# Attention on one core: row sums from pairs of probability tiles added on GpSimd, and their inverse spread by DMA

### Which function is being tuned?

```python
qw = splat_weights(q)                      # exp(-distance to 16 centres), per head
kw = splat_weights(k)
logits = jnp.einsum('bihs,bjhs->bijh', qw, kw) / temp
attn = jax.nn.softmax(logits, axis=2)
out = jnp.einsum('bijh,bjhd->bihd', attn, v).reshape(b, t, d)
return out @ out_w.T
```

### Which lines change?

- Probabilities stand in a ring of four instead of two. GpSimd adds the tiles of slots 2b and 2b+1 into a new buffer, and PE multiplies ones with it once, behind the mix of slot 2b+3. ScalarE waits for that addition before it overwrites either tile.
- The two spreading matmuls are gone. Eight transfers per group copy the inverse sums to the partitions that need them, and GpSimd, not VectorE, multiplies them with the mixed values.
- The second maximum of a slot stands ahead of the mix in four slots (5, 11, 17, 23) instead of behind the first in five; maxima otherwise stand behind the sums, or behind the mix in the slot ahead of such a slot.
- All eight weight turns are in the last pair; ScalarE makes the high part and VectorE the low part straight from PSUM.
- The semaphores of an earlier stage (codes) are cleared and freed when it ends, and the constants for the spreading matmuls are no longer made.

```diff
@@ -984,120 +985,158 @@
     blocks = mixer_hi.shape[2]
     depth = width // (2 * pairs)
     key_starts = [min(THIRD * c, n_nodes - THIRD) // 2 * 2 for c in range(3)]
-    slots = pairs * 3 * tiles
+    per_pair = 3 * tiles
+    groups = 3 * pairs
+    slots = groups * tiles
     maxima = 3 * tiles
+    twice = (5, 11, 17, 23)
+    turn_at = 26
+    weights_at = (3, 5, 7, 9, 14, 16, 18, 20)
 
     def sides(s):
 
-        p, n = divmod(s, 3 * tiles)
-        steps = []
-        if n % tiles == 2 and s >= tiles:
-            steps.append(("spread", s // tiles - 1))
+        p, n = divmod(s, per_pair)
+        early, middle, late = [], [], []
         if p + 1 < pairs:
-            if n < 25:
-                first = n + n // 5
-                steps += [("max", p * maxima + m) for m in range(first, first + (2 if n % 5 == 4 else 1))]
-            if n == 26:
-                steps.append(("turn", p))
-        if n in ((25, 28) if p + 1 < pairs else (4, 7)):
-            steps.append(("weights", 2 * p + (n > 25 or n == 7)))
-        return steps
+            m = p * maxima + n + sum(d < n for d in twice)
+            if n in twice:
+                early.append(("max", m))
+                late.append(("max", m + 1))
+            elif n < turn_at:
+                (middle if n + 1 in twice else late).append(("max", m))
+            elif n == turn_at:
+                late.append(("turn", p))
+        elif n in weights_at:
+            late.append(("weights", weights_at.index(n)))
+        return early, middle, late
     with ExitStack() as ctx:
...
+        prob = sb("prob", [R, 4, 2, THIRD])
+        both = sb("both", [R, 2, 2, THIRD])
...
         total = sb("total", [128, HALF])
         inverse = sb("inverse", [128, HALF])
-        divided = sb("divided", [128, 2, THIRD])
+        spread = sb("spread", [128, 2, THIRD])
...
         shift_hi = sb("shift_hi", [2 * tiles, R], F32R)
...
                 w, o = divmod(j, blocks)
                 if j >= 2:
-                    sp.wait_ge(s["w_turned"], j - 1)
+                    sp.wait_ge(s["side_done"], before_weights + j - 1)
                 sp.dma_start(raw[:, j % 2, :], (graph_w, out_w)[w][o * 128:(o + 1) * 128, :]).then_inc(raw_in[j % 2], 16)
...
+            def spread_out(g):
+
+                sp.wait_ge(s["inverse_ready"], g + 1)
+                if g >= 2:
+                    sp.wait_ge(s["divide_done"], g - 1)
+                for h in range(2):
+                    for q in range(2):
+                        source = depth * h + 32 * q
+                        for r in range(2):
+                            row = depth * h + 32 * r
+                            sp.dma_start(spread[row:row + 32, g % 2, q * HALF:(q + 1) * HALF],
+                                         inverse[source:source + 32, :]).then_inc(spread_in[g % 2], 16)
...
             for p in range(pairs - 1):
+                spread_out(3 * p)
+                spread_out(3 * p + 1)
                 sp.wait_ge(s["shift_parted"], p + 1)
                 for h in range(2):
...
                         sp.dma_start(q_codes[row:row + 1, p + 1, 0:n_nodes].bitcast(F32),
                                      part[h * tiles:(h + 1) * tiles, :].bitcast(F32)).then_inc(s["shift_in"], 16)
-                load(2 * p + 2)
-                load(2 * p + 3)
+                spread_out(3 * p + 2)
+            for j in range(2, 6):
+                load(j)
+            spread_out(groups - 3)
+            load(6)
+            load(7)
+            spread_out(groups - 2)
+            spread_out(groups - 1)
 
...
         def _(pool):
-            def part_weights(j):
...
-            def part_mixed(g):
...
             pool.wait_ge(s["offset_in"], 16)
             for t in range(tiles):
                 nc.gpsimd.tensor_tensor(x_tiles[:, t, :], x_tiles[:, t, :], offset[:, :], ALU.add).then_inc(s["offset_added"], 1)
                 pool.wait_ge(s["offset_added"], t + 1)
-            for g in range(3 * pairs):
-                if g % 3 == 2 and g < 3 * pairs - 1:
-                    part_weights(g // 3 * 2)
-                    part_weights(g // 3 * 2 + 1)
-                if g == 3 * pairs - 3:
-                    part_weights(2 * pairs - 2)
-                    part_weights(2 * pairs - 1)
-                part_mixed(g)
+            def part_mixed(g):
+                p, c = divmod(g, 3)
+                own = slice(c * THIRD, (c + 1) * THIRD)
+                pool.wait_ge(s["mixed_out"], g + 1)
+                pool.wait_ge(spread_in[g % 2], 16 * 8 * (g // 2 + 1))
+                nc.gpsimd.tensor_tensor(mixed[:, g % 2, :], mixed[:, g % 2, :], spread[:, g % 2, :], ALU.mult).then_inc(s["divide_done"], 1)
+                pool.wait_ge(s["divide_done"], g + 1)
+                nc.gpsimd.tensor_copy(q_codes[:, p, own], mixed[:, g % 2, :]).then_inc(s["hi_ready"], 1)
+                pool.wait_ge(s["hi_ready"], g + 1)
+                nc.gpsimd.tensor_tensor(mixed_lo[:, p, own], mixed[:, g % 2, :], q_codes[:, p, own].bitcast(F32), ALU.subtract).then_inc(s["parted"], 1)
+
+            for b in range(slots // 2):
+                pool.wait_ge(s["prob_ready"], 2 * b + 2)
+                if b >= 2:
+                    pool.wait_ge(s["sums_done"], b - 1)
+                nc.gpsimd.tensor_tensor(both[:, b % 2, :, :], prob[:, 2 * b % 4, :, :], prob[:, 2 * b % 4 + 1, :, :],
+                                        ALU.add).then_inc(s["both_ready"], 1)
+                if b % (tiles // 2) == 4 and b > tiles // 2:
+                    part_mixed(b // (tiles // 2) - 1)
+            part_mixed(groups - 1)
+            pool.wait_ge(s["parted"], groups)
 
         @block.scalar
         def _(act):
+            def mixed_out(g):
+                act.wait_ge(s["mix_done"], tiles * (g + 1))
+                if g >= 2:
+                    act.wait_ge(s["parted"], g - 1)
+                nc.scalar.copy(mixed[:, g % 2, :], ps[:, 4, 0:THIRD]).then_inc(s["mixed_out"], 1)
+
             for n in range(slots):
                 act.wait_ge(s["logits_ready"], n + 1)
-                if n >= 2:
-                    act.wait_ge(s["mix_done"], n - 1)
-                nc.scalar.activation(prob[:, n % 2, :, :], ps[0:R, 2 * (n % 2):2 * (n % 2) + 2, 0:THIRD], ACT.Exp,
+                if n >= 4:
+                    act.wait_ge(s["mix_done"], n - 3)
+                    act.wait_ge(s["both_ready"], (n - 4) // 2 + 1)
+                nc.scalar.activation(prob[:, n % 4, :, :], ps[0:R, 2 * (n % 2):2 * (n % 2) + 2, 0:THIRD], ACT.Exp,
                                      scale=inv_temp[:, 0:1]).then_inc(s["prob_ready"], 1)
-                g = n // tiles
-                if n % tiles == 0 and g:
-                    act.wait_ge(s["mix_done"], n)
-                    if g >= 3:
-                        act.wait_ge(s["divide_done"], g - 2)
-                    nc.scalar.copy(mixed[:, (g - 1) % 2, :], ps[:, 4, 0:THIRD]).then_inc(s["mixed_out"], 1)
-            act.wait_ge(s["mix_done"], slots)
-            nc.scalar.copy(mixed[:, (3 * pairs - 1) % 2, :], ps[:, 4, 0:THIRD]).then_inc(s["mixed_out"], 1)
+                if n % tiles == 0 and n:
+                    mixed_out(n // tiles - 1)
+                for kind, j in sides(n - 1)[2] if n else []:
+                    if kind == "weights":
+                        act.wait_ge(s["side_done"], before_weights + j + 1)
+                        hi, lo = halves(j)
+                        nc.scalar.copy(hi, turned()).then_inc(s["w_hi_ready"], 1)
+            mixed_out(groups - 1)
...
         @block.vector
...
             def totals(g):
 
-                dve.wait_ge(s["mix_done"], tiles * (g + 1))
+                dve.wait_ge(s["sums_done"], tiles // 2 * (g + 1))
+                if g:
+                    dve.wait_ge(s["inverse_ready"], g)
                 nc.vector.tensor_copy(total[:, :], ps[:, 5, 0:HALF]).then_inc(s["totals_out"], 1)
 
             def invert(g):
                 dve.wait_ge(s["totals_out"], g + 1)
                 if g >= 1:
-                    dve.wait_ge(s["divide_done"], g)
+                    dve.wait_ge(spread_in[(g - 1) % 2], 16 * 8 * ((g - 1) // 2 + 1))
                 nc.vector.reciprocal(inverse[:, :], total[:, :]).then_inc(s["inverse_ready"], 1)
 
...
@@ -1135,39 +1176,35 @@
...
-                elif kind == "weights":
-                    if i >= 2:
-                        dve.wait_ge(s["w_parted"], 2 * i - 2)
-                    nc.vector.tensor_copy(turned[:, i % 2, :], ps[:, 6, :]).then_inc(s["w_turned"], 1)
-                    dve.wait_ge(s["w_turned"], i + 1)
-                    dve.sem_inc(s["side_free"], 1)
                 else:
-                    dve.wait_ge(s["mixed_out"], i + 1)
-                    if i >= 2:
-                        dve.wait_ge(s["parted"], i - 1)
-                    nc.vector.tensor_tensor(divided[:, i % 2, :], ps[:, 6, 0:THIRD], mixed[:, i % 2, :], ALU.mult).then_inc(s["divide_done"], 1)
```

(102 more changed lines are left out.)

### What did one profiled run look like?

The page is one execution under the profiler, slowest core; times in us unless marked ns, Lnnn a source line. Parts: engine busy times, 40 slices in busy tenths (PEclk is TensorE's granted clock), DMA queues, the critical chain, the costliest instruction groups (busy, mean ns, idle before and its releaser), DMA issues. The chain is left out here.

```text
span 1176.0 us, 14091 instructions
## 1 busy us (share of the span) xinstructions
PE 903.9 (77%) x5577; PEld 614.6 (52%) x5577; DVE 605.5 (51%) x952; ACT 274.0 (23%) x412; POOL 98.4 (8%) x118
## 2 busy tenths in 40 slices
PE   0279999346658999888888899893677999999950
PEld 0179877215655455333333334672554777777740
DVE  2448763459970111564655621356334555555567
ACT  1146641100000100544444455101301111111100
POOL 1000000410000111411010031000000000000005
PEclk9999999755557998899999999897556999999985
DMA  1121000000000000000000000000002111111002
GB/s 47 47 72 54 1 1 1 12 1 1 1 2 7 0 1 0 28 1 20 1 20 1 1 20 1 1 1 0 2 1 72 36 36 36 36 36 36 0 17 87
DMA packets 20283, 21.67 MB, mean 18 GB/s; under 512 B 7578, under 2 KB 12730, under 8 KB 20231
## 3 DMA queue, kind: packets, MB, share of 16 engines
q1 hardware_dynamic: 20135, 20.78, 5.9%
q10 hardware_dynamic: 96, 0.16, 0.0%
HBM read 18.25 MB, written 2.56 MB: 18 GB/s over the span
## 5 line engine op out<-in xcount | busy, mean ns | idle before, releaser
L1091 ACT ACTIVATE attention_prob<-attention_ps,mixing_inv_temp 125x836 f32<-125x836 f32 x120 | 114.9, 958 | 138.5 <-PE attention_ps L1173 138.2
L1124 DVE TENSOR_REDUCE attention_part_max<-attention_ps 125x2 f32<-125x836 f32 x90 | 92.4, 1026 | 58.6 <-PE attention_ps L1202 58.6
L1186 PE MATMUL attention_ps<-attention_prob,layer_values 125*32 125x418 f32 x960 | 111.5, 536 | 2.1 <-ACT attention_prob L1091 1.2
L548 PE MATMUL graph_ps<-edges_adj,early_projected 125*128 125x500 f32 (+1 forms) x240 | 87.9, 528 | 4.7 <-DMA graph_bias<-in_L_gnn_b 4.7
L1557 DVE SCALAR_TENSOR_TENSOR mixture_mixed<-experts_ps,mixture_share,mixture_mixed 125x512 f32<-125x512 f32 x80 | 59.4, 750 | 45.6 <-PE experts_ps L1603 45.6
L1592 PE MATMUL experts_ps<-layer_q_codes,experts_w_hi 128*128 128x500 f32 (+1 forms) x192 | 68.2, 355 | 7.7 <-DVE experts_w_lo L1538 7.7
L298 PE MATMUL adjacency_ps<-adjacency_code_hot,adjacency_row_hot 125*128 125x100 f16 x500 | 50.8, 273 | 27.8 <-DVE adjacency_code_hot L259 27.8
L548 PEld LDWEIGHTS graph_ps<-edges_adj,early_projected 125*128 125x128 f32 x240 | 46.7, 196 | 45.2 <-issue 38.6
L1603 PE MATMUL experts_ps<-experts_w_hi,experts_act_hi 128*125 128x512 f32 x160 | 64.0, 400 | 6.9 <-DVE mixture_mixed L1557 6.9
L1592 PE MATMUL experts_ps<-layer_k_codes,experts_w_hi 128*128 128x500 f32 (+1 forms) x192 | 68.2, 355 | 0.0
L1592 PE MATMUL experts_ps<-layer_q_codes,experts_w_lo 128*128 128x500 f32 (+1 forms) x192 | 68.0, 354 | 0.0
(11 more groups left out here) (301 smaller groups left out, 1693.8 us busy)
## 6 DMA issues: line engine op xcount, KB each, us to landing
experts_raw<-in_L_ffn_W SPq DMA_DIRECT2D x16, 512.0 KB, 3.7
codes_raw<-in_L_mix_qkv_w SPq DMA_DIRECT2D x12, 256.0 KB, 2.7
layer_x_tiles<-in_x SPq DMA_DIRECT2D x1, 2500.0 KB
out<-mixture_mixed SPq DMA_DIRECT2D x10, 250.0 KB
attention_raw<-in_L_gnn_W SPq DMA_DIRECT2D x4, 256.0 KB, 3.9
attention_raw<-in_L_mix_out_w SPq DMA_DIRECT2D x4, 256.0 KB, 2.9
codes_w<-in_L_gnn_W SPq DMA_DIRECT2D x1, 512.0 KB, 4.5
attention_offset<-in_L_gnn_b SPq DMA_DIRECT2D x1, 250.0 KB
```

The costliest lines, as they stand in the source:

```text
L548: last = nc.tensor.matmul(ps[:, 3 * (done % 2) + c, 0:b - a], projected[:, t, m * 128:(m + 1) * 128], adj[0:R, t, a:b], start=(t == 0), st ...
L1091: nc.scalar.activation(prob[:, n % 2, :, :], ps[0:R, 2 * (n % 2):2 * (n % 2) + 2, 0:THIRD], ACT.Exp, scale=inv_temp[:, 0:1]).then_inc(s["p ...
L1124: nc.vector.tensor_reduce(part_max[:, :, t, c], ps[0:R, 6:8, 0:THIRD], AX.X, ALU.max).then_inc(s["side_free"], 1)
L1186: nc.tensor.matmul(ps[row:row + 32, 4, 0:THIRD], values[:, t, own:own + 32], prob[:, n % 2, h, :], start=(t == 0), stop=(t == tiles - 1), ...
```

### What were the times without the change?

| what | value |
|---|---|
| profiled execution, device time | 1178.13 us |
| its span on the core | 1176.0 us |
| mean granted TensorE clock | 0.867 |
| PE busy | 903.9 us (77%) |
| VectorE busy | 605.5 us (51%) |
| ScalarE busy | 274.0 us (23%) |
| GpSimd busy | 98.4 us (8%) |
| attention, 472 to 742 us: PE busy | 232.73 us of 270.00 |
| same stretch: VectorE, ScalarE, GpSimd busy | 130.92, 121.92, 46.36 us |

### What did the forecast say?

PE in program order was taken to bound attention, nearly tied with VectorE's maxima in 25 of 30 slots per pair. 1178.1 - 18 - 11 + 10.7 + 4.5 = 1164 us, 8 times in 10 between 1153 and 1175.

### Did it help?

New time over old: 1.0123, so slower.

The changed kernel takes 1191.81 us (median of three, 1190.47 to 1194.68) against 1178.15 us before: a ratio of 1.0123, interval 1.0093 to 1.0153. It is slower, by 13.7 us, where 1164 us, and so a faster kernel, was forecast.

The account below looks back on a forecast made before the run.

Parts of the forecast that it names:

- slots and spreads, pairs 1 to 3: In the first three pairs, shorter slots with maxima gain 7 us and spreads off PE 11 us: 18 us.
- PE waits for the first addition: At attention's start, PE waits for GpSimd's first addition, behind ten offset additions, until 493.0 us: 10.7 us lost.
- slots of the last pair: In the last pair, without maxima, halved sums and removed spreads gain 8 to 13 us, taken as 11.
- tail: After the last tiles, the addition's 2.1 us less overlapped mix, and transfers costing more than two matmuls: 4.5 us lost.
- The rival in the prediction: In the slots, GpSimd's additions at 3 us beside VectorE leave no gain: 1184 us; no chance of its own given.

### Why was the prediction wrong?

**Main cause.** The change ran 13.7 us slower (1191.8 against 1178.15 us) because it put three long standstills on PE's path, which together cost 25 us: with all three undone the kernel took 1166.5 us. Undone one at a time, they gave:

| what was undone alone | kernel | gained |
|---|---|---|
| ten offset additions on GpSimd ahead of its first addition of probabilities | 1178.7 us | 13.1 us |
| a weight load behind eight spreading transfers in the transfer queue | 1184.9 us | 6.9 us |
| the last group's inverse spread by eight transfers instead of two matmuls | 1187.4 us | 4.4 us |

The gains that were to outweigh them came short as well: 11.7 us are left without the three, where the forecast had 29 us against 15.2 us of losses. They do not come from the halved sums: with the three undone and the sums made in every slot again, nothing added on GpSimd, the kernel took 1164.1 us (ratio to the kernel before 0.9871, 0.9845 to 0.9896, against 0.9898, 0.987 to 0.9926, with half the sums).

**Where the 27.8 us went.** Read from the profiles, in us, with what was gained below zero. The start is the difference of pair 1 with the offset additions moved (64.0 against 77.8 us), the load that of the last pair with two loads moved ahead (64.1 against 71.6 us), and the tail runs from the last logits to the next stage (8.8 us before, 15.8 us after).

| term | forecast | measured |
|---|---|---|
| slots and spreads, pairs 1 to 3 | -18 | -13.6 |
| PE waits for the first addition | +10.7 | +13.8 |
| slots of the last pair | -11 | -2.3 |
| a weight load in the transfer queue | 0 | +7.5 |
| tail | +4.5 | +7.0 |
| outside attention | 0 | +1.6 |

**The stall at the start: foreseen, its price too low.** The forecast put 10.7 us on PE waiting for the first addition behind the offset additions. The trace has 10.90 us. Taking the offset additions out of the way gained 13.1 us, since the stall also let the granted clock fall: the 10.4 us of work behind it ran at 0.52, the 1.2 GHz level, with the mix at 1.62 us where it takes 0.91. The step that failed was to price a standstill by its length.

**The last pair and the tail: the largest miss.** The forecast had 11 us gained in the last pair and 4.5 us lost at the tail, 6.5 us to the good. The last pair with its tail went from 59.4 to 71.6 us, 12.2 us to the bad: 18.7 of the 27.8 us missed. Two steps failed. The first is the transfer queue, which the sum left out. It starts transfers in order, at about 0.62 us each (5.0 us for eight), and the third weight's load started at 703.78 us, 8.3 us after its buffer was free, so that PE stood for 5.26 us; moving two loads ahead of them gave 6.9 us. At the tail the same eight issues put the product 6.4 us behind the reciprocal; two matmuls and VectorE end it 1.9 us behind. The tail's 4.5 us were an estimate without a row.

The second is the gain of the slots themselves, 11 us, of which 2.3 came. A slot without sums did get shorter, from 1.57 to 1.22 us, but that is 0.35 us for every second slot, about 5 us, where the forecast took 0.23 us for each of thirty, 6.9 us. It also put all eight weight turns into this pair, which had two of them, and counted nothing for the six more. With the three standstills undone, a slot with a turn takes 2.16 us there, where it takes 1.57 us without:

```profile
688.06 0.45 PE L1223 MATMUL attention_ps<-layer_q_codes,layer_k_codes 64*125 64x418 f32 x2
...
689.63 0.66 PE L1267 MATMUL attention_ps<-layer_ident,attention_raw 128*128 128x128 f32 x4
690.22 0.46 PE L1223 MATMUL attention_ps<-layer_q_codes,layer_k_codes 64*125 64x418 f32 x2
```

Six more at 0.59 us make 3.5 us, and half clock in the pair's first three slots, which take 6.7 us instead of 5.1, another 1.6 us.

**The slots with maxima: pace right, gain given back.** The forecast read that without sums a slot falls to 1.58 us, since the round through VectorE bounds it, and with sums stays at 1.77 us. The trace has 1.59 and 1.77 us. The forecast summed this and the spreads taken off PE to 18 us over three pairs, 6 us each. Of these, 11 us were put down to the spreads of these three pairs; at its own 0.91 us that is all twelve groups, nine would be 8.2 us, and the last pair's term counts three of them again. Pair 1, without the stall at its start, gained 5.3 us, pairs 2 and 3 gained 5.4 and 2.9 us. The rest went into a wait that the sum had left untouched, PE's wait for the next pair's shift, which grew from 2.1 to 2.5 us to 3.5 to 3.8 us, with half clock for about 4 to 7 us behind it. The slots behind the turned maxima covered 3.1 us of the shift's way instead of 4.0. And the way itself grew from 6.1 to 6.5 us to 6.6 to 6.9 us: VectorE's cast of the shift, which takes 0.22 us where GpSimd is idle, took 0.78 us before the change and 1.22 to 1.24 us after, and in each case ended when GpSimd's instruction beside it did. With the three standstills undone, nine throw-away matmuls ahead of each of these waits took the kernel from 1166.5 to 1159.1 us. They do no useful work, so nearly all of these 7.4 us was the price of the clock; in the profiles 1.5 of 10.1 us was an earlier shift. Pairs 1 to 3 then took 18.5 us less than before the change, near the forecast's 18; with the spreads counted as they were, that is partly luck.

**The rival in the prediction did not happen.** GpSimd's additions beside VectorE were said to run perhaps at 3 us; they take 1.97 us, under the 2.1 us that the sum used, and behind the start PE waits for them once, 0.8 us, and ScalarE never. (The forecast's rate, 1.35 us for 512 columns, gives 2.2 us.) Its 1184 us lies on the side of the measured 1191.8 us, but by luck, as slow additions were its cause. The "GPSIMD Engine Reference" page of the Trainium skill, section 3.1, gives 4,497 ns for an addition of 2,048 float32 columns; an estimate by it for 836 columns is 1.84 us, and the trace's 1.97 us is near it.

**What stays open.** The 14 us by which the kernel with sums in every slot and the three edits beats the kernel before were not taken apart: spreads off PE, maxima behind the sums, four probability tiles instead of two, and all weight turns in the last pair are in it together. That GpSimd's addition holds up VectorE's cast is read from their ends and from the kernel without additions; no run moved that addition alone. How the attention stage starts 0.6 us later and the rest of the program takes about 1 us longer was not tested either.

### What carries over to other kernels?

When an engine that was idle is put on the path, list everything already in its queue, and in the queue that starts its transfers, in program order; the price is what stands ahead, not what the new work takes. Price a standstill of PE by its length plus the slow work behind it, read off a place in the trace where one already happens. When work moves into another stage, count it there. And work taken from a stage whose end is set by a chain through other engines gains little there: before summing a saving over all slots, look for the wait that ends each stage, ask whether the saved work was covering it, and ask what the new work does to the engines and the queue that the chain goes through.

### What did the runs show of the hardware?

- Less work on PE made pairs slower: 56.1 us busy in a pair of 68.0 us at a mean granted clock of 0.90, against 57.9 us busy in 64.2 us at 0.97. The first kernel with throw-away matmuls in one wait per pair took 64.0 us.
- Behind waits of 3.5 to 4.4 us the low clock lasted between about 4 and 9.5 us though PE was busy, so one standstill costs different amounts from place to place. A wait of 1.61 us was followed by half clock for over 3 us in one kernel, one of 2.06 us by none in another.
- A cast of 20 x 125 values on VectorE took 0.22 us with GpSimd idle, 0.78 us beside a subtraction on GpSimd and 1.22 to 1.29 us beside an addition there, and ended 0.08 or 0.09 us behind GpSimd's instruction each time. VectorE's maxima, read from PSUM, took 1.03 us on average with GpSimd's additions and without them.
- Eight transfers of 26.1 KB, started one after the other from one queue, held that queue for about 5 us, in places 5.4 to 5.8 us.
